# DLRM tower on one core: the last block's columns and tiles reordered, its x1 in halves, its dots in four banks

## The diff under test

The entries of the last two blocks in the lists change. The last block's columns stand earlier, its tiles, high parts, low parts and squares at other steps, and its x1, dots and store of x1 leave the lists, as do the dots of the block before. Behind the lists a new stretch follows the last tile: x1 is stored, transposed and split in halves, and the eight dots of the last two blocks go to four banks, `copies[0:3]` and `sums[0]`, and are stored by ScalarE and VectorE. Group 2's second layer is issued at 4.0 instead of 2.72 products a step, its tower steps stand earlier, and its dense part is multiplied inside its tower step instead of being added from `h1_dense`. The banks of the last tower change.

```diff
-                dict(layer2=6.49, rate=2.72, tower=(22.71, 30.79)))
-GROUP_SCALAR = (..., (21.63, 26.88, 34.6))
-GROUP_VECTOR = (23.59, 23.68, 25.09)
+                dict(layer2=6.49, rate=4.0, tower=(18.0, 23.6)))
+GROUP_SCALAR = (..., (16.4, 20.7, 26.0))
+GROUP_VECTOR = (23.59, 23.68)
+LAST_TENSOR = dict(columns=-3.4, tile=(0.0, 1.0, 2.0, 3.0, 3.6, 4.0), sum_squares=3.8)
+LAST_SCALAR = dict(columns=-2.7, high=(-1.73, -1.71, -0.8, -0.66, 0.2, 0.6), squares=-0.6)
+LAST_VECTOR = dict(columns=-4.13, low=(-2.36, -1.86, -1.18, -0.66, -0.1, 0.1), squares=0.0)
+TURNED = dict(tensor=8.68, scalar=8.0, vector=7.5)
...
+            if k == BLOCKS - 1:
+                table.update(last)
+                for name in ("x1", "dot", "sums"):
+                    table.pop(name, None)
+            if k == BLOCKS - 2:
+                table.pop("dot", None)
+                table["x1"] = TURNED[engine]
...
-        h1_banks = [*copies, sums[0]]
+        end_banks = [*copies, sums[0]]
+        h1_banks = [*ring, *copies[0:2]]
         z2_bank = sums[1]
-        h2_banks = [tower, ring[0]]
-        y_bank = ring[1]
+        h2_banks = [tower, copies[2]]
+        y_bank = sums[0]
...
+            # VectorE, behind its list
+            store_end_dots(1, LAST - 1, 0)
+            dve.wait_ge(ring_full, ring_no["dot", LAST - 2, SUBS - 1] + 1)
+            for h in range(2):
+                dve.wait_ge(end_high, h + 1)
+                at = slice(HALF * h, HALF * h + HALF)
+                nc.vector.tensor_tensor(turned_lo[:, BUFFER, at, :], ring[h]..., turned_hi[:, BUFFER, at, :],
+                                        ALU.subtract).then_inc(end_low, 1)
+            store_end_dots(2, LAST - 1, 1)
+            store_end_dots(4, LAST - 1, 3)
+            store_end_dots(6, LAST, 1)
+            store_end_dots(8, LAST, 3)
...
+            # ScalarE, behind its list
+            act.wait_ge(tile_used, TILES * BLOCKS)
+            for h in range(2):
+                nc.scalar.copy(x1[:, at], sums[BUFFER][:, at]).then_inc(end_x1, 1)
+            for h in range(2):
+                act.wait_ge(end_turned, h + 1)
+                nc.scalar.copy(turned_hi[:, BUFFER, HALF * h:HALF * h + HALF, :], ring[h]...).then_inc(end_high, 1)
+            store_end_dots(3, LAST - 1, 2)
+            store_end_dots(5, LAST, 0)
+            store_end_dots(7, LAST, 2)
...
+            # TensorE, tower step 1
+                        if g >= SUMMED:
+                            pe.matmul(to, wtd_sb[:, cols], dense_t[:, GROUP * g:GROUP * g + GROUP], start=True, stop=False)
...
+            # TensorE, behind its list (waits on single stores left out)
+            end_dot(LAST - 1, 0)
+            end_turn(0)
+            end_turn(1)
+            for s in range(1, SUBS):
+                end_dot(LAST - 1, s)
+            end_dot(LAST, 0)
+            end_dot(LAST, 1)
+            end_dot(LAST, 2)
+            end_dot(LAST, 3)
+            end_dense(0)
+            end_dense(1)
+            end_dense(2)
+            end_dense(3)
             for i in range(FIELDS):
                 last_second_layer(i)
```

More of the change, by code:

```diff
@@ L24 @@
 GROUPS = BATCH // GROUP
+SUMMED = GROUPS - 2
 COLS = BLOCK * DIM
@@ L130 @@
                 dict(layer2=6.11, rate=2.84, tower=(24.45, 27.61, 30.02)),
-                dict(layer2=6.49, rate=2.72, tower=(22.71, 30.79)))
-GROUP_SCALAR = ((23.33, 26.23, 29.15, 32.32), (22.1, 26.57, 28.3, 32.76), (21.63, 26.88, 34.6))
-GROUP_VECTOR = (23.59, 23.68, 25.09)
+                dict(layer2=6.49, rate=4.0, tower=(18.0, 23.6)))
+GROUP_SCALAR = ((23.33, 26.23, 29.15, 32.32), (22.1, 26.57, 28.3, 32.76), (16.4, 20.7, 26.0))
+GROUP_VECTOR = (23.59, 23.68)
[3 more added lines that the diff above has]
+TURNED = dict(tensor=8.68, scalar=8.0, vector=7.5)
 PACE = {0: ("tile", 3, 4), 2: ("tile", 3, 5), 3: ("tile", 2, 0), 4: ("tile", 2, 2), 6: ("tile", 2, 3),
@@ L145, in orders @@
     for k in range(BLOCKS):
-        for items, table in ((pe, tensor), (act, scalar), (dve, vector)):
+        for items, table, last, engine in ((pe, tensor, LAST_TENSOR, "tensor"), (act, scalar, LAST_SCALAR, "scalar"),
+                                           (dve, vector, LAST_VECTOR, "vector")):
+            table = dict(table)
+            if k == BLOCKS - 1:
[5 more added lines that the diff above has]
+                table["x1"] = TURNED[engine]
             for name, steps in table.items():
@@ L150, in orders @@
                 else:
-                    items.extend((STEPS * k + step, (name, k, n)) for n, step in enumerate(steps)
-                                 if items is not act or (name, k) != ("dot", BLOCKS - 1) or n % 2 == 0)
+                    items.extend((STEPS * k + step, (name, k, n)) for n, step in enumerate(steps))
     for g in range(GROUPS - 1):
@@ L158, in orders @@
         act.extend((end + step, ("tower", g, n)) for n, step in enumerate(group_scalar[g]))
-        dve.append((end + group_vector[g], ("h1", g)))
-    pe.append((STEPS * (BLOCKS - 1) + tensor["x1"] - 0.01, ("last_dense",)))
+        if g < SUMMED:
+            dve.append((end + group_vector[g], ("h1", g)))
     return [[what for _, what in sorted(items, key=lambda x: x[0])] for items in (pe, act, dve)]
@@ L225, in build @@
         z2 = sb("z2", [P, GROUP])
-        h1_dense = sb("h1_dense", [P, H1 // P, GROUP * (GROUPS - 1)])
+        h1_dense = sb("h1_dense", [P, H1 // P, GROUP * SUMMED])
         h1 = sb("h1", [P, H1 // P, GROUP])
@@ L285, in build @@
         h1_summed = sem("h1_summed")
-        last_dots = sem("last_dots")
+        end_x1 = sem("end_x1")
+        end_turned = sem("end_turned")
+        end_high = sem("end_high")
+        end_low = sem("end_low")
+        end_dots = sem("end_dots")
+        end_by_act = sem("end_by_act")
+        end_by_dve = sem("end_by_dve")
         last_z2_full = sem("last_z2_full")
@@ L323, in dots_at, with by_sample @@
             return dots[:, g % 2, :, at:at + SUB].rearrange("p i b -> p b i")
+        def by_sample(of):
+            return of[:, 0:SUB * WIDE].rearrange("p (b i) -> p b i", i=WIDE)
         def dots_of(n):
-            return ring[n % 2][:, 0:SUB * WIDE].rearrange("p (b i) -> p b i", i=WIDE)
+            return by_sample(ring[n % 2])
+        HALF = SUBS // 2
+        LAST, BUFFER = BLOCKS - 1, (BLOCKS - 1) % 2
         block = ctx.enter_context(nc.Block())
@@ L550, in _, with store_end_dots @@
                  "squares": square_low, "x1": turned_low, "h1": h1_sum}[what[0]](*what[1:])
[L552 to L555, removed]
+            def store_end_dots(number, k, s):
+                dve.wait_ge(end_dots, number)
+                nc.vector.tensor_copy(dots_at(k, s), by_sample(end_banks[s])).then_inc(end_by_dve, 1)
+            store_end_dots(1, LAST - 1, 0)
[3 more added lines that the diff above has]
+                at = slice(HALF * h, HALF * h + HALF)
+                nc.vector.tensor_tensor(turned_lo[:, BUFFER, at, :], ring[h][:, 0:HALF * P].rearrange("p (s h) -> p s h", h=P),
+                                        turned_hi[:, BUFFER, at, :], ALU.subtract).then_inc(end_low, 1)
+            store_end_dots(2, LAST - 1, 1)
+            store_end_dots(4, LAST - 1, 3)
+            store_end_dots(6, LAST, 1)
+            store_end_dots(8, LAST, 3)
             dve.wait_ge(tower_in, 16 * 6)
@@ L631, in tower_step @@
                     last = nc.scalar.copy(z2[:], tower[:, 0:GROUP])
-                if step == 1:
+                if step == 1 and g < SUMMED:
                     act.wait_ge(h1_summed, g + 1)
                     last = nc.scalar.activation(h1[:], h1[:], ACT.Relu)
+                elif step == 1:
+                    for n in range(H1 // P):
+                        last = nc.scalar.activation(h1[:, n, :], tower[:, GROUP * n:GROUP * n + GROUP], ACT.Relu,
+                                                    bias=bt1_sb[:, n:n + 1])
                 if step == 2:
@@ L647, in store_dense @@
                     act.wait_ge(dense_full, n + 1)
-                    nc.scalar.activation(h1_dense[:, n, :], dense_banks[n][:, 0:GROUP * (GROUPS - 1)], ACT.Identity,
+                    nc.scalar.activation(h1_dense[:, n, :], dense_banks[n][:, 0:GROUP * SUMMED], ACT.Identity,
                                          bias=bt1_sb[:, n:n + 1]).then_inc(dense_stored, 1)
@@ L655, in _, with store_end_dots @@
                  "dot": store_dots, "tower": tower_step}[what[0]](*what[1:])
+            act.wait_ge(tile_used, TILES * BLOCKS)
+            act.wait_ge(ring_full, ring_no["x1", LAST - 1] + 1)
+            for h in range(2):
+                at = slice(HALF * P * h, HALF * P * h + HALF * P)
+                nc.scalar.copy(x1[:, at], sums[BUFFER][:, at]).then_inc(end_x1, 1)
+            act.wait_ge(ring_full, ring_no["dot", LAST - 2, SUBS - 1] + 1)
+            for h in range(2):
+                act.wait_ge(end_turned, h + 1)
+                nc.scalar.copy(turned_hi[:, BUFFER, HALF * h:HALF * h + HALF, :],
```

(66 more changed lines are left out.)

## The program it belongs to

```python
e = stack([tbl_f[ids[:, f]] for f in range(39)], axis=1)          # (512, 39, 16)
x1 = einsum('bid,bjd,ijh->bhd', e, e, W0.reshape(39, 39, 128))    # first layer
x2 = einsum('bid,bjd,ijh->bhd', e, x1, W1.reshape(39, 128, 128))  # second layer
z = concatenate([x1.sum(-1), x2.sum(-1)], axis=1)                 # (512, 256)
h = maximum(concatenate([z, dense_ctx], axis=1) @ W_top1 + b_top1, 0)
h = maximum(h @ W_top2 + b_top2, 0)
y = h @ W_top3
```

## The kernel as it stood

| | |
|---|---|
| time, median of 3 runs | 248.93 us (247.52 to 250.1) |
| profiled execution: its time | 250.1 us |
| its span in the profile | 248.3 us |
| TensorE busy | 205.1 us (83%) |
| VectorE busy | 183.1 us (74%) |
| ScalarE busy | 148.0 us (60%) |
| GpSimd busy | 153.7 us (62%) |
| chain that ended last, by engine | PE 46%, POOL 30%, issue 11%, DMA 7%, DVE 4% |

### Profiler output for the unedited kernel

How to read it: one execution, slowest core, us unless ns; L and a number is a source line. 1 busy time by engine, 2 the same in 40 slices (tenths; PEclk the granted TensorE clock), 3 DMA queues, 4 the chain that set the end, 5 groups by cost and what they waited for, 6 DMA issues and landing times.

```text
span 248.3 us, 3982 instructions
## 1 busy us (share of the span) xinstructions
PE 205.1 (83%) x1198; PEld 163.3 (66%) x1212; DVE 183.1 (74%) x340; ACT 148.0 (60%) x280; POOL 153.7 (62%) x161
## 2 busy tenths in 40 slices
PE   0367376594988699999998989999989699999796
PEld 0123134473755488888785868888758588888795
DVE  1487495886998978897998879889797878871201
ACT  2034345393978566768586758596968474965202
POOL 4877777777777777777777777777777860000000
PEclk9999859798899799999999999999999889999999
DMA  6302417162111101110111111101011110000000
GB/s 178 92 7 70 133 33 197 28 183 56 20 28 16 30 13 27 17 30 12 28 16 27 17 23 18 30 14 32 11 25 17 25 16 22 8 22 10 0 3 0
DMA packets 15592, 9.51 MB, mean 38 GB/s; under 512 B 7937, under 2 KB 14913, under 8 KB 15570
## 3 DMA queue, kind: packets, MB, share of 16 engines
q1 hardware_dynamic: 10578, 7.96, 11.7%
q0 software_dynamic: 4992, 1.29, 5.2%
HBM read 6.50 MB, written 0.00 MB: 26 GB/s over the span
## 4 chain that ended last, share of the span: by engine, by line
PE 46%; POOL 30%; issue 11%; DMA 7%; DVE 4%; ACT 1%; POOLq 0%
POOL gathered L414 27%; PE tower L768 8%; DMA gathered<-table,rows 6%; PE copies L718 6%; PE sums L732 4%; PE sums L733 4%; PE sums L734 4%; PE sums L804 4%; PE ring L757 3%; PE ring L759 3%; PE ring L758 3%; POOL tenth L414 2%; PE tower L786 1%; DVE turned L494 1%; PE ring L746 1%
## 5 line engine op out<-in xcount | busy, mean ns | idle before, releaser
L414 POOL DMA_INDIRECT gathered<-table,rows x144 | 141.4, 982 | 43.9 <-issue 38.1
L514 DVE TENSOR_TENSOR prod_lo<-prod,prod_hi 128x512 fp32r<-128x512 f32 x96 | 65.2, 693 | 3.9 <-ACT prod_hi L592 3.8
L506 DVE TENSOR_TENSOR prod<-first,copies 128x512 f32<-128x512 f32 x96 | 63.8, 680 | 3.5 <-ACT first L583 2.7
L592 ACT CAST prod_hi<-prod 128x512 fp32r<-128x512 f32 x96 | 58.0, 626 | 7.3 <-DVE prod L506 7.3
L718 PE MATMUL copies<-turned,sel_sb 128*128 128x512 bf16 x98 | 37.7, 428 | 24.8 <-DVE turned L494 24.4
L626 ACT COPY dots<-ring 128x320 f32<-128x320 f32 x62 | 42.8, 749 | 9.7 <-PE ring L759 8.6
L732 PE MATMUL sums<-prod_hi,w_hi 128*128 128x512 f32 x96 | 47.7, 496 | 0.7 <-DVE prod_lo L514 0.6
L768 PE MATMUL tower<-dots,w_sb 128*128 128x128 f32 x234 | 39.5, 279 | 2.6 <-DVE turned L494 2.3
L768 PEld LDWEIGHTS tower<-dots,w_sb 128*128 128x128 f32 x234 | 37.6, 194 | 4.8 <-issue 0.8
L733 PE MATMUL sums<-prod_lo,w_hi 128*128 128x512 f32 x96 | 38.9, 405 | 0.0
L734 PE MATMUL sums<-prod_hi,w_lo 128*128 128x512 f32 x96 | 38.7, 403 | 0.0
(11 more groups left out here) (92 smaller groups left out, 255.9 us busy)
## 6 DMA issues: line engine op xcount, KB each, us to landing
diag<-columns SPq DMA_DIRECT2D x128, 20.0 KB
w_sb<-w SPq DMA_DIRECT2D x13, 192.0 KB, 2.6
gathered<-table,rows POOLq DMA_INDIRECT x144
wt_sb<-wt SPq DMA_DIRECT2D x4, 256.0 KB, 3.1
sel_f<-sel SPq DMA_DIRECT2D x1, 448.0 KB, 3.0
w0a<-w_ij SPq DMA_DIRECT2D x1, 448.0 KB, 4.6
w0b<-w_ji SPq DMA_DIRECT2D x1, 448.0 KB, 5.8
tenth<-table,rows POOLq DMA_INDIRECT x12, 2.3
```

Of the source, the lines that this page charges most:

```text
L414: return pool.indirect_dma_start(to, None, table, bass.IndirectOffsetOnAxis(ap=rows[:, at:at + 1], axis=0))
L506: nc.vector.tensor_tensor(prod[:, m % NPROD, :], first[:, k % 2, :], copies[n % 3][:], ALU.mult)\
L514: nc.vector.tensor_tensor(prod_lo[:, m % NPART, :], prod[:, m % NPROD, :], prod_hi[:, m % NPART, :], ALU.subtract).then_inc(lo_ready, 1)
L592: nc.scalar.copy(prod_hi[:, m % NPART, :], prod[:, m % NPROD, :]).then_inc(hi_ready, 1)
```

## Expected

From about 200 us the prediction took TensorE's work plus its few waits to set the kernel's end. Its terms, -1.8 + 0.9 + 0.3 - 1.1 - 0.5 + 0.3, summed to -1.9 us: 247.0 us, range 244.8 to 249.4.

## Measured

Change in run time: +1.8%.

The change made the kernel slower, by 1.8%: the ratio to the kernel before is 1.0184, 95% interval 1.0129 to 1.0239. Before, the median of 12 runs was 249.12 us. Of the 12 runs of the changed kernel four lay at 252.9 to 254.0 us, and these are what the ratio compares; eight lay at 257.9 to 260.7 us with a lower mean granted clock (0.934 to 0.954 against 0.959 to 0.966), so that its plain median is 258.19 us; no trace of those eight was kept, and why they came so often stays open.

What follows compares the result with a forecast made beforehand.

Steps and rivals of the forecast that it cites:

- that is neutral as long as TensorE stays full: Group 2's tower product (1.79 us) only moves ahead of the last tile; claimed to change nothing while TensorE is full.
- 0.3 us for the last block's tile work pulled together: Last block: VectorE's products and low parts must run ahead of six nearly adjacent tiles; +0.3 us.
- strongest risk: Bunched tiles outrun VectorE and ScalarE by 2 to 3 us, early second layer delays a copy: 250.5 us; no own chance.
- four dense products at 0.22 us, 0.9 us in all: Group 2's tower step: its dense part, now multiplied there, adds four products; +0.9 us.
- 1.8 us for the removed waits on dots: Kernel's tail: eight dots over four banks, stores split over two engines, hide nearly all waits on dot stores; -1.8 us.
- the second layer in the gap: Before block 14's copies: about five more group 2 second-layer products fill TensorE's 2.3 us wait for turned rows; -1.1 us.
- 0.5 us for that: After the wait on turned rows: a shorter wait may spare part of the 0.50 granted clock; -0.5 of 1.5 us.

## Review

### Why the prediction was wrong

The forecast was 247.0 us, slightly faster; the runs compared took 252.9 to 254.0 us, 1.8% more than before.

The main cause of the loss is the order of ScalarE's and VectorE's lists around the last two blocks. It made TensorE, which sets the time there, wait 0.7, 1.6 and 1.7 us. Below, the stretch is the time from the turning of block 14's rows to the start of the last second layer: 36.7 us before, 39.9 after. With only those list places moved, tiles, halves and the new ending kept, the ratio to the kernel before fell from 1.018 to 1.001 and the stretch to 36.2 us. The second cause is group 2's tower step, 4.2 us instead of 1.8; with its dense part added by VectorE again as well, the ratio was 0.994 and the stretch 33.9 us.

- *Failed: "that is neutral as long as TensorE stays full", and 0.3 us for the last block's tile work pulled together.* Moving group 2's tower ahead was priced at nothing, on TensorE alone, and TensorE did not stay full: it idled 4.0 us in three new waits. ScalarE had to come along: it stood 4.14 us at the copy of group 2's second layer, with squares ready behind it, so that it took block 13's transposes 1.8 us after they were done, and later it did four relus (1.13 us) ahead of the x1 that TensorE waited for. The early columns took one of two ring banks that the dots needed. Nor did the tiles outrun the splitting, which the forecast named as its strongest risk: where only list places were moved, no wait on low parts came up. Moving the two ScalarE entries alone gave back 2.7 us of the stretch, the columns alone 1.6 (one trace each), both 3.7. The Trainium skill, page "TensorE: Matmul & The Clock Gate", section "Architectural detail: the array is 16× 32×32, not 1× 128×128", calls the queues of ScalarE and VectorE strict FIFO. The trace agrees: ScalarE idled 4.14 us ahead of one copy, until 208.70 us, and began the squares behind it at 208.86; with the copy moved further down the list it began the same squares at 204.50.
- *Failed: four dense products at 0.22 us, 0.9 us in all.* They cost 2.4 us. The 0.22 us came from a product of 16 rows that followed others of its kind; here each stood between products of 128 rows, and both the narrow one and the next one took 0.41 to 0.42 us for its pair of instructions. With the same products arranged so that the height changes four times instead of eight the step took 3.45 us: about 0.19 us for each change. The Trainium skill, page "TensorEngine Tiling (Array Packing)", section "Key Properties", says that changing the tiling mode drains TensorE. A cost by the change of height, not by the product, fits that; no run here shows the drain itself, nor that a product of 16 rows is such a mode. The trace of the kernel before held this price one row ahead of the 0.22 us: the first three of its four narrow products took 0.20 us more than three times 0.22.

```profile
225.39 0.86 PE copies L800 x6
```

- *Held in kind, but too large: 1.8 us for the removed waits on dots.* TensorE idled 0.88 us at the last old store but only 0.44 us, not 0.87, at ScalarE's, as it worked on the next dot during that store; only 1.3 us could be won. Both are gone. In the new ending eight dots, transposes and the dense part took 5.6 us from the last tile, where the dots alone of one block, the transposes, the dense part and the 1.8 us tower product had taken 6.8. The wait at ScalarE's store in the kernel before (total, times, longest):

```profile
PE ring L757 <- ACT dots L626: 0.4, 1, 0.4
```

- *Held, in part by luck: the second layer in the gap.* Five of its products, 1.1 us, left the stretch as forecast (46 instructions in it instead of 56). That the wait for block 14's turned rows fell by just as much, from 2.3 to 1.2 us, is in part luck: the rows also came 0.85 us later, and in the six kernels of the experiments, with the same lists up to there, the wait was 0.3 to 1.2 us. Before, the granted clock was 0.50 from 197 to 200 us; after, it was 1.00 there. The forecast counted 0.5 us for that; all the slices of 1 us from 196 to 201 before add up to 1.7 us of clock lost. That the shorter wait spared it is not shown: with only the dense part given back to VectorE, TensorE waited 2.2 us for block 14's x1, and the clock stayed at 1.00.

Summed over the stretch: 4.0 us of new waits and 2.4 us of tower step, against some 1.1 for the gap filled, 1.7 of clock and 1.3 for the waits on dots, make 2.3 us; 3.2 were measured. The rest may be the first products after each wait, which ran slower (0.39 us instead of 0.15 for the first product of a dot, 0.66 instead of 0.44 for the transposes), but was not tested by itself.

### What to carry to other kernels

When work is moved on one engine, follow each item's partners in the other engines' lists: an engine that reads in order and is sent early to a result that is late holds up everything behind it, however ready. A shared ring of two banks turns a reader's lateness into the writer's wait, so an item put early into the ring must also be read early. And price a product where it will stand, not by a row in which it has neighbours of its own height.

### What the runs showed of the hardware

- A product of 16 rows between products of 128 rows took 0.41 us, and the product of 128 rows right behind it 0.42 us, where 0.22 us is usual for two instructions of 128 columns, at a granted clock of 1.00. Four changes of height fewer saved 0.77 us.
- In the kernel before TensorE waited 2.3 us, until 195.8 us, and from about 197 us its granted clock was 0.50 for about 3.5 us (1.2 GHz instead of 2.4). After waits of 1.2, 1.6 and 1.7 us in the changed kernel's profiled run, and after one of 2.2 us where only the dense part was added by VectorE again, it stayed at 1.00.
